# Reading the expert contributions back: who signals, who sums and who stores

### Which function is being tuned?

```python
x = x + ga * attention(h1)
...
buf = zeros(E, C, D).at[sorted_eid, pos].set(x[tok], mode='drop')
g, u = split(einsum('ech,ehf->ecf', buf, w13), 2)
eo = einsum('eci,eih->ech', silu(g) * u, w2)
routed = zeros_like(x).at[tok].add(eo[sorted_eid, pos] * flat_w[order][:, None])
shared = (silu(x @ shared_gate_w) * (x @ shared_up_w)) @ shared_down_w
out = x1 + gb * (h + routed + shared)      # x1 is the stream behind the attention
```

### What was edited?

SyncE waits for the scatters' own semaphores in place of GpSimd's signal, reads the tiles, and then issues the stores of the output, which ScalarE issued before. TensorE sums tiles 1, 2, 4, 5 and 7 with 20 diagonals (16 before) and runs 18 products with the identity, whose result nothing reads, between its last expert and the sums. ScalarE scales the first row of tiles 0, 3 and 6; VectorE adds the other three rows to it, gates every tile and adds every tile to the residual. GpSimd has no work behind its signal, for which TensorE, VectorE and ScalarE still wait. `fill_dropped` now waits for SyncE's reads and reads the tiles again at its end; it runs only when rows were dropped.

```diff
--- before.py
+++ after.py
@@ -47,9 +47,12 @@
 AHEAD = 2
 LAG = 1 + AHEAD
 WARM = 4
-DIAGS = TILES // 2 * TOPK
-
-COMBINED = [0] + [n for m in range(1, TILES - 1, 2) for n in (m + 1, m)] + [TILES - 1]
+SCALED = (0, 3, 6)
+SUMMED = (1, 2, 4, 5, 7)
+DIAGS = len(SUMMED) * TOPK
+SPIN = 18
+
+COMBINED = (0, 1, 3, 2, 4, 6, 5, 7)
 FILL = 8
 FILLS = E * CAP // P // FILL
 LN_EPS, RMS_EPS, GATE_MIN = 1e-5, 1e-6, 0.25
@@ -158,8 +161,8 @@
 
         contrib = sb("contrib", [P, TILES, TOPK, D])
 
-        diag = wm[:, :, :].rearrange("p k n -> p (k n)")[:, 0:TILES // 2 * TOPK * P].rearrange(
-            "p (i k m) -> p i k m", i=TILES // 2, k=TOPK)
+        diag = wm[:, :, :].rearrange("p k n -> p (k n)")[:, 0:DIAGS * P].rearrange(
+            "p (i k m) -> p i k m", i=len(SUMMED), k=TOPK)
         zeros = contrib[:, 0:3, :, :].rearrange("p a k d -> p (a k d)")[:, 0:FILL * ROW]
 
         beyond = sb("beyond", [P, TILES * TOPK])
@@ -325,10 +329,15 @@
             expert_trips(sp, prefetch)
 
 
-            sp.wait_ge(contrib_ready, 1)
+            for r in range(XRING):
+                sp.wait_ge(returned[r], 16 * NH * (E // XRING))
             contrib_rows = contrib_dram.rearrange("(n p k) d -> n p k d", p=P, k=TOPK)
             for n in range(TILES):
                 sp.dma_start(contrib[:, n, :, :], contrib_rows[n]).then_inc(contrib_loaded[n], 16)
+            out_tiles = out.rearrange("b (n p) d -> (b n) p d", p=P)
+            for i, n in enumerate(COMBINED):
+                sp.wait_ge(out_ready, i + 1)
+                sp.dma_start(out_tiles[n], res[:, n, :]).then_inc(stored, 16)
             sp.wait_ge(stored, 16 * TILES)
 
 
@@ -634,13 +643,16 @@
             down(E - 1, UNROLL - 1, n_ahead[-1 - AHEAD])
 
 
+            for i in range(SPIN):
+                pe.matmul(b_sim[:, 0:D], ident[:, :], rows[:, 0, 0:D], start=True, stop=True)
+
             pe.wait_ge(diag_ready, DIAGS)
             pe.wait_ge(eo_ready, E)
-            for n in range(1, TILES, 2):
-                i = n // 2
+            pe.wait_ge(contrib_ready, 1)
+            for i, n in enumerate(SUMMED):
                 pe.wait_ge(contrib_loaded[n], 16)
                 for k in range(TOPK):
-                    mm = pe.matmul((b_q, b_k, b_v, b_o)[i][:, 0:D], diag[:, i, k, :], contrib[:, n, k, :],
+                    mm = pe.matmul((b_q, b_k, b_v, b_o, b_in)[i][:, 0:D], diag[:, i, k, :], contrib[:, n, k, :],
                                    start=(k == 0), stop=(k == TOPK - 1))
                 mm.then_inc(sum_mm, 1)
 
@@ -928,20 +940,26 @@
             eo_evac(E - 1, UNROLL - 1)
 
 
-            for n in COMBINED:
+            dve.wait_ge(contrib_ready, 1)
+            for m, n in enumerate(COMBINED):
                 total = contrib[:, n, 0, :]
-                if n % 2 == 0:
-                    dve.wait_ge(contrib_loaded[n], 16)
-                    dve.tensor_scalar(total, total, wts[:, n, 0:1], None, ALU.mult).then_inc(acc_step, 1)
+                if n in SCALED:
+                    i = SCALED.index(n)
+                    dve.wait_ge(first_scaled, i + 1)
                     for k in range(1, TOPK):
-                        dve.wait_ge(acc_step, TOPK * (n // 2) + k)
+                        if k > 1:
+                            dve.wait_ge(acc_step, (TOPK - 1) * i + k - 1)
                         dve.scalar_tensor_tensor(out=total, in0=contrib[:, n, k, :], scalar=wts[:, n, k:k + 1], in1=total,
                                                  op0=ALU.mult, op1=ALU.add).then_inc(acc_step, 1)
+                    dve.wait_ge(acc_step, (TOPK - 1) * (i + 1))
+                    summed = total
                 else:
-                    i = n // 2
+                    i = SUMMED.index(n)
                     dve.wait_ge(sum_mm, i + 1)
-                    dve.tensor_tensor(total, (b_q, b_k, b_v, b_o)[i][:, 0:D], modB[:, n // NT, 3, :],
-                                      ALU.mult).then_inc(sum_gated, 1)
+                    summed = (b_q, b_k, b_v, b_o, b_in)[i][:, 0:D]
+                dve.tensor_tensor(total, summed, modB[:, n // NT, 3, :], ALU.mult).then_inc(sum_gated, 1)
+                dve.wait_ge(sum_gated, m + 1)
+                dve.tensor_tensor(res[:, n, :], res[:, n, :], total, ALU.add).then_inc(out_ready, 1)
 
 
         @block.scalar
@@ -1058,7 +1076,7 @@
                 for j in range(u * DIAGS // UNROLL, (u + 1) * DIAGS // UNROLL):
                     i, k = j // TOPK, j % TOPK
                     act_e.activation(diag[:, i, k, :], ident[:, :], ACT.Copy,
-                                     scale=wts[:, 2 * i + 1, k:k + 1]).then_inc(diag_ready, 1)
+                                     scale=wts[:, SUMMED[i], k:k + 1]).then_inc(diag_ready, 1)
 
             for u in range(AHEAD):
                 xT_evac(u, u)
@@ -1076,10 +1094,10 @@
             expert_trips(act_e, experts)
 
 
-            out_tiles = out.rearrange("b (n p) d -> (b n) p d", p=P)
-            for i, n in enumerate(COMBINED):
-                act_e.wait_ge(out_ready, i + 1)
-                act_e.dma_start(out_tiles[n], res[:, n, :]).then_inc(stored, 16)
+            act_e.wait_ge(contrib_ready, 1)
+            for n in SCALED:
+                act_e.wait_ge(contrib_loaded[n], 16)
+                act_e.activation(contrib[:, n, 0, :], contrib[:, n, 0, :], ACT.Copy, scale=wts[:, n, 0:1]).then_inc(first_scaled, 1)
 
 
         @block.gpsimd
...
@@ -1206,18 +1231,6 @@
                 fill_dropped()
             pool.sem_inc(contrib_ready, 1)
 
-
-            for n in COMBINED:
-                total = contrib[:, n, 0, :]
-                if n % 2 == 0:
-                    pool.wait_ge(acc_step, TOPK * (n // 2 + 1))
-                    pool.tensor_tensor(total, total, modB[:, n // NT, 3, :], ALU.mult).then_inc(scaled_done, 1)
-                    pool.wait_ge(scaled_done, n // 2 + 1)
-                else:
-                    pool.wait_ge(sum_gated, n // 2 + 1)
-                if n == 0:
-                    pool.wait_ge(base_done, B)
-                pool.tensor_tensor(res[:, n, :], res[:, n, :], total, ALU.add).then_inc(out_ready, 1)
 
 
 # ---- launch: one core; inputs and outputs as the reference has them ----
```

More of the change, by code:

```diff
@@ L224, in adaln_block @@
         contrib_loaded = [sem(f"contrib_loaded{n}") for n in range(TILES)]
-        acc_step, sum_mm, sum_gated, scaled_done, out_ready = [sem(x) for x in (
-            "acc_step", "sum_mm", "sum_gated", "scaled_done", "out_ready")]
+        acc_step, sum_mm, sum_gated, first_scaled, out_ready = [sem(x) for x in (
+            "acc_step", "sum_mm", "sum_gated", "first_scaled", "out_ready")]
         stored = sem("stored")
         drop_step, drop_dma, drop_zeroed = sem("drop_step"), sem("drop_dma"), sem("drop_zeroed")
+        contrib_reloaded = sem("contrib_reloaded")
         block = ctx.enter_context(nc.Block())
@@ L1135, in step @@
                     pool.wait_ge(drop_step, n_done[0])
+                for n in range(TILES):
+                    pool.wait_ge(contrib_loaded[n], 16)
                 pool.memset(drop_row, 0.0).then_inc(drop_step, 1)
@@ L1171, in fill_dropped @@
                     pool.wait_ge(drop_dma, 16 * (3 * i + 3))
+                rows_again = contrib_dram.rearrange("(n p k) d -> n p k d", p=P, k=TOPK)
+                for n in range(TILES):
+                    pool.dma_start(contrib[:, n, :, :], rows_again[n]).then_inc(contrib_reloaded, 16)
+                pool.wait_ge(contrib_reloaded, 16 * TILES)
             base_row = pool.to_reg(0)
```

### What does the profiler show before the change?

The page is one execution under the profiler, slowest core; times in us unless marked ns, Lnnn a source line. Parts: engine busy times, 40 slices in busy tenths (PEclk is TensorE's granted clock), DMA queues, the critical chain, the costliest instruction groups (busy, mean ns, idle before and its releaser), DMA issues.

```text
span 199.7 us, 3336 instructions
## 1 busy us (share of the span) xinstructions
PE 143.5 (72%) x775; PEld 117.6 (59%) x776; DVE 119.7 (60%) x394; ACT 65.7 (33%) x146; POOL 90.1 (45%) x111
## 2 busy tenths in 40 slices
PE   7599999978485459406999899979998893009800
PEld 5156887867364348305999799957977782007500
DVE  6245686989979357921365567746676665027910
ACT  3233247535122500303454344424454762000000
POOL 6000000007778777730057566776566447105650
PEclk9999999999888857975799999999999999556985
DMA  5999599999933322237479999799999912179630
GB/s 180 387 391 425 127 383 428 415 347 353 363 116 108 112 108 108 82 93 234 108 191 295 301 306 343 261 271 267 340 287 323 354 66 78 39 285 412 250 105 0
DMA packets 31400, 48.15 MB, mean 241 GB/s; under 512 B 3935, under 2 KB 26245, under 8 KB 30352
## 3 DMA queue, kind: packets, MB, share of 16 engines
q1 hardware_dynamic: 25880, 36.69, 54.8%
q0 software_dynamic: 3792, 8.53, 11.6%
q10 hardware_dynamic: 1704, 2.63, 3.5%
HBM read 29.59 MB, written 20.20 MB: 249 GB/s over the span
## 4 chain that ended last, share of the span: by engine, by line
PE 39%; DVE 19%; DMA 15%; issue 10%; POOL 6%; ACT 3%; SPq 3%; POOLq 1%; DVEq 0%
PE bank L588 13%; PE bank L599 7%; PE bank L574 5%; DMA sb_xin<-slots 4%; DMA sb_wa<-in_L_attn_w_attn_dram 4%; POOL slots L1119 4%; DMA contrib<-sb_eo,sb_back_i 3%; DMA sb_contrib<-contrib 2%; DVE sb_contrib L938 2%; PE bank L361 2%; PE bank L462 2%; PE bank L643 2%; DVE sb_bn L652 2%; DVE sb_res L692 1%; DVE sb_gated L685 1%
## 5 line engine op out<-in xcount | busy, mean ns | idle before, releaser
L1190 POOL DMA_INDIRECT contrib<-sb_eo,sb_back_i x47 | 45.7, 973 | 37.8 <-DVE sb_back_i L896 22.0
L1119 POOL DMA_INDIRECT slots<-sb_rows,sb_slot_i x32 | 32.1, 1004 | 50.3 <-DVE sb_slot_i L775 40.9
L588 PE MATMUL bank<-sb_xT,sb_w_sb 128*128 128x128 f32 (+3 forms) x256 | 40.5, 303 | 3.4 <-ACT sb_xT L1047 1.9
L588 PEld LDWEIGHTS bank<-sb_xT,sb_w_sb 128*128 128x128 f32 x256 | 35.7, 198 | 5.5 <-issue 5.1
L1047 ACT ACTIVATE sb_xT<-bank 128x512 f32<-128x512 f32 x32 | 19.1, 597 | 29.9 <-PE bank L574 28.4
L599 PE MATMUL bank<-sb_w_sb,sb_act 128*128 128x256 f32 x94 | 25.8, 383 | 1.1 <-DVE sb_eo L906 0.6
L901 DVE TENSOR_TENSOR sb_act<-sb_g_act,bank 128x256 f32<-128x256 f32 x32 | 13.5, 421 | 20.0 <-ACT sb_g_act L1052 16.5
L574 PE MATMUL bank<-sb_ident,sb_xin 128*128 128x128 f32 x94 | 16.7, 291 | 10.5 <-DMA sb_xin<-slots 10.3
L906 DVE COPY sb_eo<-bank 128x512 f32<-128x512 f32 x32 | 21.8, 681 | 0.0
L574 PEld LDWEIGHTS bank<-sb_ident,sb_xin 128*128 128x128 f32 x94 | 12.7, 150 | 14.9 <-issue 12.4
L643 PE MATMUL bank<-sb_contrib,sb_wm 128*128 128x256 f32 x32 | 8.9, 439 | 13.9 <-DMA sb_contrib<-contrib 13.9
(11 more groups left out here) (143 smaller groups left out, 225.5 us busy)
## 6 DMA issues: line engine op xcount, KB each, us to landing
slots<-sb_contrib SPq DMA_DIRECT2D x8, 1056.0 KB, 11.8
sb_w_sb<-in_L_ffn_w_dram SPq DMA_DIRECT2D x32, 256.0 KB, 4.1
sb_xin<-slots SPq DMA_DIRECT2D x16, 264.0 KB, 5.0
sb_w_sb<-in_L_ffn_w_dram SPq DMA_DIRECT2D x32, 128.0 KB, 4.8
sb_contrib<-contrib SPq DMA_DIRECT2D x8, 512.0 KB, 6.8
sb_xin<-slots SPq DMA_DIRECT2D x16, 132.0 KB, 3.8
sb_modB<-mod_rows SPq DMA_DIRECT2D x4, 512.0 KB, 11.6
sb_res<-in_L_attn_x_dram SPq DMA_DIRECT2D x4, 256.0 KB, 9.3
```

The costliest lines, as they stand in the source:

```text
L588: mm = pe.matmul(two((b_q, b_k)[u % 2])[:, i, 0:width], w13_sb[:, u, k, i * I:(i + 1) * I], xT[:, u % 2, k, 0:width], start=(k == 0), stop ...
L1119: pool.indirect_dma_start(slots_dram, bass.IndirectOffsetOnAxis(ap=slot_i[:, j, k:k + 1], axis=0), rows[:, j, :], None, bounds_check=E * C ...
L1190: pool.indirect_dma_start(contrib_dram, bass.IndirectOffsetOnAxis(ap=back_i[:, r, h:h + 1], axis=0), eo[:, r, h, :], None, bounds_check=la ...
```

### What were the times without the change?

| | |
|---|---|
| time, median of 3 runs | 201.12 us (200.27 to 201.74) |
| profiled execution | 201.48 us, span 199.7 us |
| busy in the span | PE 143.5, DVE 119.7, POOL 90.1, ACT 65.7 us |
| TensorE's granted clock, 170 to 180 us | 0.50 of full |
| TensorE's granted clock, 185 to 190 us | 1.00 of full |
| DMA engines' busy share, 180 to 185 us | 1.03, at 413 GB/s |
| reads of contributions | 8 of 512 KB, median 6.8 us from issue to landing |
| stores of the output | 8 of 128 KB, median 1.7 us; last issued at 193.0 us |
| two diagonals on ScalarE (L1060) | 0.68 us, in each of the last eight experts |

### Faster or slower?

Change in run time: -3.8%.

The kernel after takes 192.79 us (median of 4 runs, 192.48 to 192.98) against 201.13 us before: a ratio of 0.962, interval 0.958 to 0.966, or 8.3 us less. The forecast was 196.9 us with a range of 194.8 to 199.0, so the direction was right, and the 4.2 us forecast are half of what was measured. The profiled execution took 192.98 us, its span 191.3.

The account below looks back on a forecast made before the run. The prediction took the tail as exposed, its 4.19 MB of reads bound by the DMA engines. From 201.13 us before, -2.7 (earlier reads) - 2.0 (last tile) + 0.5 (diagonals) = -4.2 gave 196.9 us, range 194.8 to 199.0.

Parts of the forecast that it names:

- Early reads: Tail, after the last scatter: SyncE waits for the scatters themselves, not GpSimd's signal, taking about 2.7 us out.
- A shorter way behind the last tile: Behind the last tile: four products, a gating and an addition take roughly 3.0 us against 5.07, 2.0 us less.
- The spin would hold the clock: TensorE's sum of the last tile: spinning products should hold the full clock, so four products take 2.0 us.
- Four more diagonals cost 0.5 us: ScalarE's last trip: four more diagonals, 0.34 us each, part hidden behind the scatters, charged 0.5 us.
- The rival, a slower signal of GpSimd: After the scatters: reads slow GpSimd's 2.71 us to 8, combination starts at 180, time about 201 us; within 1% 0.09.
- -2.7 - 2.0 + 0.5: Whole tail: earlier reads, shorter way behind the last tile and the diagonals' charge, together -4.2 us.

Follow-up runs that it names:

- GpSimd emptied alone: Kernel before, with GpSimd given no work behind its signal and VectorE gating and adding all tiles; 195.28 us against 199.93, ratio 0.9751.

### Why was the prediction half right?

**The main cause.** The 8.3 us have two halves, and the larger is one that the prediction lacked. About 3.5 us come from an earlier last addition, and about 4.6 us from the end of the program: GpSimd's first drain takes 6.53 us where GpSimd is idle (6,527 ns in the kernel after; a second one took 40 ns), and before the change it began only at 190.8 us, with GpSimd's last additions, and ended at 199.5, 4.7 us after SyncE had seen the last store land (194.8). After the change GpSimd has nothing to do behind its signal, drains from 174.6 to 181.1 us beside the sums, and the span ends at 191.3, 2.1 us after the last store was issued (189.2). One instruction shows it: the kernel before with a drain of GpSimd written behind its signal, and nothing else changed, took 196.81 us against 201.23 (ratio 0.9793). In reverse, the kernel after in which GpSimd merely waits for the last addition before it leaves took 197.85 us on a chip where the kernel before took 199.93, and its part from the landing of the last scatter to the end grew from 19.7 to 24.3 us.

**Early reads: right, but smaller in the whole.** The prediction took 2.7 us off for reads that no longer wait for GpSimd's conditional. Alone, on the kernel before, they brought the last addition 2.4 us closer to the scatters' landing and took the time from 199.93 to 197.77 us. In the kernel after TensorE could begin the last tile's sum 14.29 us behind that landing, against 16.04 before: 1.75 us less. The eight reads took longer there, 14.2 us from the first issue to the last landing against 13.1; the cause of that stays open.

**A shorter way behind the last tile: right.** The prediction put 2.0 us on it, from TensorE's sum at the full clock and VectorE without GpSimd beside it. From the start of the last tile's sum to the end of the last addition it was 3.29 us (185.85 to 189.14), against 5.07 before: 1.78 us less. The two gains, 1.75 and 1.78, are the 3.5 us by which the last addition came closer to the scatters' landing, where 4.2 were forecast net. Three multiply-adds took 1.52 or 1.53 us throughout, against 2.28 beside GpSimd before; with nothing changed but that VectorE did GpSimd's gatings and additions, they took 1.52 or 1.53. The timeline of the kernel before has both:

```profile
181.90 1.53 DVE L938 SCALAR_TENSOR_TENSOR sb_contrib<-sb_contrib,sb_wts 128x256 f32<-128x256 f32 x3
...
184.32 1.59 POOL L1220 TENSOR_TENSOR sb_res<-sb_res,sb_contrib 128x256 f32<-128x256 f32 x2
184.42 2.28 DVE L938 SCALAR_TENSOR_TENSOR sb_contrib<-sb_contrib,sb_wts 128x256 f32<-128x256 f32 x3
...
187.59 1.59 POOL L1220 TENSOR_TENSOR sb_res<-sb_res,sb_contrib 128x256 f32<-128x256 f32 x2
187.69 2.28 DVE L938 SCALAR_TENSOR_TENSOR sb_contrib<-sb_contrib,sb_wts 128x256 f32<-128x256 f32 x3
```

They took 2.28 us in the two stretches in which GpSimd's additions ran, and 1.53 at 178.58 and 181.90, where GpSimd was idle. How GpSimd's additions slow them, no run shows.

**The spin would hold the clock: not in the profiled execution.** The prediction counted on it. The 18 products took 7.93 us and ended at 174.34; the first tile to sum could start at 177.11, and its sum took 3.15 us, with the granted clock at 0.50 from 178 to 181 us. VectorE waited 1.45 us for it and was then the engine that ended last; the last tile's sum ran at a granted clock of 1.00, as forecast. Of two other traces with the same spin the clock fell in one too and stayed at 1.00 in the other. Without any spin the first sum took 3.77 us and by one trace of each kernel the end came 0.35 to 0.7 us later behind the scatters' landing, so the spin is a small part of the gain.

**Four more diagonals cost 0.5 us: not seen.** The prediction charged this for ScalarE's extra work ahead of the last scatter. From the first transposition of the experts to the issue of the last scatter, the four profiled kernels with 16 diagonals took 75.2 to 77.9 us, the four with 20 diagonals 74.3 to 76.0.

**The rival, a slower signal of GpSimd: did not happen.** The prediction feared that GpSimd's conditional, beside the reads, would take 8 us in place of 2.7 and hold up the sums. It took 2.9 us (171.7 to 174.6), and the signal was there before the first tile, on which ScalarE started at 175.78.

**The step that failed.** The sum, "-2.7 - 2.0 + 0.5", has no term for the end of the program: it took the 6.8 us between the last addition and the end of the span as fixed, without a reason, and they fell to 2.2. The rows before told otherwise: the last store was issued at 193.0 and stores landed 1.7 us after their issue in the median, so 5 us up to 199.7 belonged to no transfer. GpSimd's drain of 8.67 us stood in the trace, among the sequencers' instructions; GpSimd's busy time from 193.0 to 199.5 is 0.00 us, and the chain of waits showed only 0.76 us of the drain. The missing term is what took the time out of the range of 194.8 to 199.0: 196.9 less 4.6 is 192.3, against 192.79 measured. The three terms of the sum were off by less, 3.5 us in place of 4.2 together.

### What carries over to other kernels?

Account for the time between the last instruction and the end of the span, and if the last store does not explain it, look at what each engine's sequencer does there: here a drain of 8.67 us ran on to 199.5, with a busy time of 0.00 us from 193.0 on. In this kernel it paid to let GpSimd leave the program early (4.6 us with GpSimd emptied alone), or to drain it in a stretch where it waits anyhow: one drain instruction there was worth 4.4 us. Whether a spin has kept TensorE's clock is to be judged by the granted clock in the windows of the work that it was meant for: with the same spin the clock held in one trace of three.

### What did the hardware show that was not expected?

GpSimd's first drain took 6,527 ns in each of the six kernels where GpSimd was idle when it began, whether that was at 173.6 us or at 187.4, beside the 4.19 MB of reads or behind them; a second drain took 40 ns, and a second one that began with three additions (2.08 us) 2,187 ns. In the kernel after the other engines' drains at the exit took 13 ns (SyncE) to 2,023 ns (TensorE's weight queue). What the 6,527 ns are spent on (the 32 scatters to the slots, the 47 back, or something else) no run here separates.
